# Row 0's x projection moved into the first stage, its biased copy to VectorE, fills first, flags loaded ahead of a row's states

**Profile.** How to read it: one execution, slowest core, us unless ns; L and a number is a source line. 1 busy time by engine, 2 the same in 40 slices (tenths; PEclk the granted TensorE clock), 3 DMA queues, 4 the chain that set the end, 5 groups by cost and what they waited for, 6 DMA issues and landing times.

```text
span 626.9 us, 5075 instructions
## 1 busy us (share of the span) xinstructions
PE 525.8 (84%) x1464; PEld 262.0 (42%) x1464; DVE 518.3 (83%) x524; ACT 341.1 (54%) x512; POOL 156.9 (25%) x126
## 2 busy tenths in 40 slices
PE   6999999347479977437998899899999789778996
PEld 5444444223247743313443343344444444555542
DVE  2999999759796759997565799999899999999443
ACT  3446534366956706584869665833571843632440
POOL 6000000202486712025615320000620033215210
PEclk8999999766575556568998899999999999997999
DMA  9200000000000000008000000000000000010103
GB/s 243 70 1 0 1 1 0 0 0 1 1 1 0 0 5 0 1 0 202 0 1 1 0 0 1 1 0 0 2 1 0 2 0 0 1 50 1 50 9 93
DMA packets 3749, 11.52 MB, mean 18 GB/s; under 512 B 412, under 2 KB 808, under 8 KB 3720
## 3 DMA queue, kind: packets, MB, share of 16 engines
q1 hardware_dynamic: 2960, 9.87, 5.9%
q10 hardware_dynamic: 760, 1.30, 0.8%
HBM read 8.02 MB, written 3.15 MB: 18 GB/s over the span
## 4 chain that ended last, share of the span: by engine, by line
PE 25%; DVE 22%; issue 4%; ACT 3%; DVEq 0%; ACTq 0%
DVE y L1747 11%; PE t_out_ps L1482 8%; PE t_ring L1473 5%; PE t_conv_ps L1542 2%; PE t_ring L1531 2%; DVE t_ema_h L1753 2%; DVE t_ema_w L1753 2%; PE t_conv_ps L1445 2%; PE t_conv_ps L1582 1%; DVE y L1715 1%; PE t_mean_ps L1451 1%; DVE u L1828 1%; PE t_conv_ps L1503 1%; PE t_out_ps L1460 1%; DVE y L1723 1%
## 5 line engine op out<-in xcount | busy, mean ns | idle before, releaser
L1747 DVE SCALAR_TENSOR_TENSOR y<-t_pad,inner_params,y 128x1024 f32<-128x1024 f32 x64 | 92.6, 1452 | 1.6
L1482 PE MATMUL t_out_ps<-y,inner_params 128*96 128x512 f32 x180 | 81.7, 604 | 2.9 <-DVE y L1731 1.8
L265 DVE SCALAR_TENSOR_TENSOR u<-c_pad,inner_params,u 128x1024 f32<-128x1024 f32 x64 | 82.2, 1284 | 2.2
L1542 PE MATMUL t_conv_ps<-t_pad,t_diag 128*128 128x512 f32 x144 | 62.6, 592 | 0.0
L1100 POOL TENSOR_TENSOR t_sum_y<-y 128x512 f32<-128x512 f32 x12 | 21.3, 1774 | 160.5 <-DVE y L1811 137.4
L196 PE MATMUL c_conv<-c_ten_pad,c_diag 128*128 128x512 f32 x128 | 55.9, 593 | 0.0
L1482 PEld LDWEIGHTS t_out_ps<-y,inner_params 128*96 128x96 f32 x180 | 29.4, 166 | 49.9 <-issue 47.4
L1531 PE MATMUL t_ring<-t_xn,model_params 96*128 96x512 f32 x96 | 44.5, 609 | 3.6 <-ACT t_pad L1238 2.2
L1473 PE MATMUL t_ring<-xz,model_params 96*128 96x512 f32 x96 | 43.7, 596 | 3.5 <-ACT t_gate L1228 3.5
L185 PE MATMUL c_ring<-xn,model_params 96*128 96x512 f32 x96 | 44.8, 625 | 0.9 <-ACT xn L382 0.9
L550 POOL TENSOR_TENSOR ssm_drive<-ssm_drive,ssm_dtu 128x528 f32<-128x528 f32 (+1 forms) x15 | 38.4, 2561 | 25.7 <-DVE ssm_drive L905 25.7
(11 more groups left out here) (191 smaller groups left out, 1029.2 us busy)
## 6 DMA issues: line engine op xcount, KB each, us to landing
u<-in_x SPq DMA_DIRECT2D x4, 768.0 KB, 9.8
xn<-in_x SPq DMA_DIRECT2D x3, 768.0 KB, 15.3
out<-u SPq DMA_DIRECT2D x3, 768.0 KB, 4.3
inner_params<-in_inner_params SPq DMA_DIRECT2D x1, 769.0 KB, 8.5
out<-u SPq DMA_DIRECT2D x2, 384.0 KB, 3.0
model_params<-in_model_params ACTq DMA_DIRECT2D x2, 288.0 KB, 8.2
xn<-in_x ACTq DMA_DIRECT2D x1, 384.0 KB, 5.3
xn<-in_x SPq DMA_DIRECT2D x1, 384.0 KB, 4.8
```

The lines of the kernel that those rows point to most:

```text
L265: dve.scalar_tensor_tensor(out, window, t.conv_w0[:, c, k:k + 1], out, ALU.mult, ALU.add).then_inc(taps_done[c], 1)
L1482: last = pe.matmul(place[:, m, :], w[:, k, m * MP:(m + 1) * MP], part(b, half, k), start=(k == 0), stop=(k == CT - 1))
L1542: last = pe.matmul(conv_ps[:, half, :, :], diag[:, k, :], pad[TEN][:, half * ROWS + di:(half + 1) * ROWS + di, dj:dj + WW], start=(k == 0) ...
L1747: dve.scalar_tensor_tensor(here, window, t.conv_w1[:, c, k:k + 1], here, ALU.mult, ALU.add).then_inc(taps_done[c], 1)
```

**Timings so far.**

| What | Value |
|---|---|
| device time, median of 3 runs | 630.81 us (628.39 to 631.09) |
| the profiled execution: its own time | 628.81 us |
| the profiled execution: its span | 626.9 us |
| busy: TensorE, VectorE, ScalarE, GpSimd | 525.8, 518.3, 341.1, 156.9 us |
| chain that ended last: TensorE, VectorE, issue, ScalarE | 25%, 22%, 4%, 3% of the span |
| busy from 122 to 128 us: TensorE, VectorE, ScalarE | 5.34, 3.43, 0.87 us |
| busy from 128 to 136 us: TensorE, VectorE, ScalarE | 3.07, 3.70, 6.61 us |
| mean granted TensorE clock, 122 to 128, 128 to 136, 136 to 157, 157 to 230 us | 0.56, 0.67, 0.58, 0.55 |
| mean granted TensorE clock from 284 us on | 0.97 |

**Task.**

```python
x = x + L0(group_norm(x))          # x is 4 images of 32 x 32 pixels, 192 channels
x = x + L1(group_norm(x))
# L0: xz = x @ W_in; x_val -> depthwise 3x3 conv + bias -> silu gives xv (384 channels); z is the gate
# four scans of xv: by rows, by rows backwards, by columns, by columns backwards. Each:
x_dbl = u @ W_x                                  # 384 -> 12 + 16 + 16
dt = softplus(x_dbl[..., :12] @ W_dt + b_dt)     # 12 -> 384
A = -exp(A_log); B_mat, C_mat = x_dbl[..., 12:28], x_dbl[..., 28:]
log_decay = cumsum(dt * A, axis=1); decay = exp(log_decay)
h = decay * cumsum(dt * B_mat * u / (decay + 1e-12), axis=1)      # for each of 16 states
y = (h * C_mat).sum(states) + u * D_param
# then layer norm of the sum of the four, * silu(z), @ W_out
# L1: projection, depthwise 3x3 conv, moving averages along both axes, layer norm, projection
```

**Modification.**

- Stage 1 ends with row 0's x projection. It runs tile by tile as the tiles of the last image get their SiLU, into two PSUM banks, one for the two image rows and one for the two image columns, so that one matmul has 256 columns instead of two of 128 (6 matmuls instead of 12). For this the PSUM banks of the first two stages become one tensor.
- ScalarE applies the last image's SiLU to tile 2 before tile 1, and VectorE adds the last tap of tile 2 between taps 4 and 5 of tile 1.
- In row 0's softplus the biased copy `pre` is made by VectorE, not by ScalarE.
- VectorE's fills at the start of stage 2 stand ahead of its work on `a_neg`.
- The flags are loaded into the three registers once, after the head and before the rest (before: one after the rest's first part, two at the row's end). ScalarE loads them before the logarithms of the head.

```diff
@@ -120,7 +119,9 @@
         stats, channel = sb("stats", [MP, NB, MT, 2, 6]), sb("channel", [MP, MT, NB, 2])
 ...
         spare = sb("spare", [1, 32])
-        ring, conv_ps, group_ps = psum("ring", [P, RING, NX]), psum("conv", [P, 2, ROWS, WW]), psum("group", [MP, MT, NB])
+        ring, conv_ps = t.banks[:, 0:RING, :], t.banks[:, 3:5, :].rearrange("p a (h w) -> p a h w", w=WW)
+        group_ps = t.banks[0:MP, 5, 0:MT * NB].rearrange("p (k b) -> p k b", k=MT)
+        row0_ps = t.banks[0:XD, 6:8, 0:2 * NB * TC]
         borders, diags, stats_done, channel_done = sem("borders"), sem("diags"), sem("stats_done"), sem("channel_done")
@@ -202,6 +203,14 @@
 ...
                     pe.matmul(conv_ps[:, 0, 0:P // WW, :], t.avg_inner[:, :], t.avg_inner[:, :], start=True, stop=True)
+
+            def project_row0(c):
+
+                here = dst[:, :, c, :, :]
+                edges = (here[:, :, 0:HH:HH - 1, :].rearrange("p b e w -> p e b w"), here[:, :, :, 0:WW:WW - 1].rearrange("p b h e -> p e b h"))
+                for axis in range(2):
+                    last = pe.matmul(row0_ps[:, axis, :], t.w_x[:, c, :], edges[axis], start=(c == ORDER[0]), stop=(c == ORDER[-1]))
+                return last
@@ -219,6 +228,12 @@
                 project(b)
 ...
                 convolve(b, 1)
+            pe.wait_ge(activated, len(VEC) * NB - 1)
+            project_row0(ORDER[0])
+            pe.wait_ge(finished, NB)
+            project_row0(TEN)
+            pe.wait_ge(activated, len(VEC) * NB)
+            project_row0(ORDER[-1]).then_inc(sems.row0_projected, 1)
@@ -298,8 +313,11 @@
             for b in range(1, NB):
 ...
                 convolve(b, 0, range(9))
-                convolve(b, 1, range(9))
+                if b < NB - 1:
+                    convolve(b, 1, range(9))
+            convolve(NB - 1, 1, range(0, 5))
             last_tap(NB - 1)
+            convolve(NB - 1, 1, range(5, 9))
@@ -362,6 +380,8 @@
                 if b < NB - 1:
 ...
                     pad_image(b + 1, TEN)
+                else:
+                    finish(b, TEN)
                 finish(b, 1)
@@ -392,12 +412,11 @@
             act.wait_ge(sems.fills, 5)
 ...
                 turn(b)
-            finish(NB - 1, TEN)
             act.wait_ge(w_dt_loaded, 16)
 ...
-def selective_scans(nc, t, u, y):
+def selective_scans(nc, t, sems, u, y):
@@ -424,9 +442,8 @@
         h_space, hc_space = sb("h", [P, CT * SEG * SW]), sb("hc", [P, CT * SEG * TP])
 ...
         top, flags = sb("top", [1, 3]), sb("flags", [1, 3], I32)
-        ps_y = psum("ps_y", [P, CT, SEG, TC])
-        ps_b, ps_c = psum("ps_b", [P, 2, NX]), psum("ps_c", [P, 2, NX])
-        ps_x = psum("ps_x", [P, NX])
+        ps_y = t.banks[:, 0:CT, :].rearrange("p k (s w) -> p k s w", w=TC)
+        ps_b, ps_c, ps_x = t.banks[:, 3:5, :], t.banks[:, 5:7, :], t.banks[:, 7, :]
@@ -498,30 +515,38 @@
         def a_column(v, k, n):
 ...
-        def rows(eng, head, rest):
+        def rows(eng, head, rest, within=False):
 ...
             eng.reg_mov(done, 0)
+
+            def load_flags(c, *wanted):
+                settle(eng, flags_ready, c + 1)
+                for place, register in wanted:
+                    eng.reg_load(register, flags[0:1, place:place + 1])
+
             with eng.Fori(0, rest_stop) as i:
                 c = eng.snap(i % HH)
-                head(c)
+                load = lambda: load_flags(c, (0, more_live), (1, rest_stop), (2, live_stop))
+                if within:
+                    head(c, load)
+                else:
+                    head(c)
+                    load()
                 rest(c, 0)
-                settle(eng, flags_ready, c + 1)
-                eng.reg_load(more_live, flags[0:1, 0:1])
                 with eng.If_ne(more_live, 0):
                     rest(c, 1)
-                eng.nop()
-                settle(eng, flags_ready, c + 1)
-                eng.reg_load(rest_stop, flags[0:1, 1:2])
-                eng.reg_load(live_stop, flags[0:1, 2:3])
                 eng.reg_alu(done, done, 1, ALU.add)
 ...
                     c = eng.snap(i % HH)
-                    head(c)
-                    settle(eng, flags_ready, c + 1)
-                    eng.reg_load(live_stop, flags[0:1, 2:3])
+                    load = lambda: load_flags(c, (2, live_stop))
+                    if within:
+                        head(c, load)
+                    else:
+                        head(c)
+                        load()
             eng.nop()
@@ -566,10 +591,16 @@
                 act.add_instruction(mybir.InstLoadActFuncSet(name=nc.get_next_instruction_name(), act_func_set_id=which))
 ...
             def copy_xd(i):
-                turns = lambda v, r: v.rearrange("p (d e s w) -> p d e s w", d=2, e=2, w=TC)[:, :, r, :, :]
-                act.wait_ge(xdbl_ready, i + 1)
-                act.activation(turns(xd_next[:, :], 0), turns(ps_x[0:XD, :], 0), ACT.Copy).then_inc(xd_copied, 1)
-                act.activation(turns(xd_next[:, :], 1), turns(ps_x[0:XD, :], 1)[:, :, :, ::-1], ACT.Copy).then_inc(xd_copied, 1)
+                turns = lambda v, r: v.rearrange("p d (e s w) -> p d e s w", e=2, w=TC)[:, :, r, :, :]
+                place = xd_next[:, :].rearrange("p (d n) -> p d n", d=2)
+                if isinstance(i, int):
+                    product = t.banks[0:XD, 6:8, 0:2 * NB * TC]
+                    act.wait_ge(sems.row0_projected, 1)
+                else:
+                    product = ps_x[0:XD, :].rearrange("p (d n) -> p d n", d=2)
+                    act.wait_ge(xdbl_ready, i + 1)
+                act.activation(turns(place, 0), turns(product, 0), ACT.Copy).then_inc(xd_copied, 1)
+                act.activation(turns(place, 1), turns(product, 1)[:, :, :, ::-1], ACT.Copy).then_inc(xd_copied, 1)
@@ -594,7 +625,6 @@
                 for k in range(CT):
 ...
                     act.activation(soft[:, k, :, :], ps_y[:, k, :, :], ACT.Abs, bias=t.b_dt[:, k:k + 1]).then_inc(abs_done, 1)
-                    act.activation(pre[:, k, :, :], ps_y[:, k, :, :], ACT.Identity, bias=t.b_dt[:, k:k + 1]).then_inc(pre_copied, 1)
                     act.wait_ge(abs_done, k + 1)
@@ -607,7 +637,7 @@
                     act.activation(here, here, ACT.Ln).then_inc(ln_done, 1)
 ...
-            def head(c):
+            def head(c, load_flags):
                 def tanh(k):
@@ -631,6 +661,7 @@
                 exponentials(c + 1)
 ...
                 act.activation(carry[:, 0, :, :], h0[:, :, :, TC], ACT.Copy).then_inc(saved[0], 1)
+                load_flags()
                 logarithms(c + 1)
@@ -688,7 +719,7 @@
             first_exponentials()
 ...
             act.wait_ge(a_steps, 6)
-            rows(act, head, rest)
+            rows(act, head, rest, within=True)
@@ -699,8 +730,8 @@
 ...
-                after(pe, xd_moved, i)
-                row = i if isinstance(i, int) else i % HH
+                pe.wait_ge(xd_moved, i)
+                row = i % HH
                 for r in range(NDIR):
@@ -773,7 +804,7 @@
                 add_up(last_job - 1)
 ...
-            project_x(0)
+            pe.sem_inc(xdbl_ready, 1)
             project_dt(0)
@@ -798,6 +829,8 @@
                 for k in range(CT):
 ...
                     if isinstance(i, int):
+                        dve.wait_ge(abs_done, k + 1)
+                        dve.tensor_scalar(pre[:, k, :, :], ps_y[:, k, :, :], t.b_dt[:, k:k + 1], None, ALU.add).then_inc(pre_copied, 1)
                         dve.wait_ge(exp_done, k + 1)
@@ -944,23 +977,23 @@
                         dve.wait_ge(rest_added, (2 * c + part) * NDIR + r + 1)
 ...
+            dve.memset(seg_mask[:, :], 1.0).then_inc(masked, 1)
+            dve.memset(decay0[:, :, :, 0], 0.0).then_inc(setup, 1)
+            dve.memset(decays[:, :, :, :, 0], 0.0).then_inc(setup, 1)
+            dve.memset(short_decays[:, :, :, :, 0], 0.0).then_inc(setup, 1)
+            dve.memset(cum[:, :, :, TC], 0.0).then_inc(setup, 1)
+            dve.tensor_scalar(half_ident[:, :], t.ident, 0.5, None, ALU.mult).then_inc(setup, 1)
+            dve.wait_ge(masked, 1)
+            dve.memset(seg_mask[:, 0:SEG * SW:SW], 0.0).then_inc(setup, 1)
             dve.wait_ge(a_exp, 1)
             dve.tensor_scalar(a_half[:, :, :], a_neg[:, :, :], -0.5, None, ALU.mult).then_inc(a_steps, 1)
-            dve.memset(seg_mask[:, :], 1.0).then_inc(masked, 1)
             dve.wait_ge(a_steps, 1)
             dve.tensor_scalar(a_neg[:, :, :], a_neg[:, :, :], -1.0, None, ALU.mult).then_inc(a_steps, 1)
-            dve.wait_ge(masked, 1)
-            dve.memset(seg_mask[:, 0:SEG * SW:SW], 0.0).then_inc(setup, 1)
             dve.wait_ge(a_steps, 2)
 ...
             dve.memset(carry[:, :, :, :], 0.0).then_inc(a_steps, 1)
-            dve.memset(decay0[:, :, :, 0], 0.0).then_inc(setup, 1)
-            dve.memset(decays[:, :, :, :, 0], 0.0).then_inc(setup, 1)
-            dve.memset(short_decays[:, :, :, :, 0], 0.0).then_inc(setup, 1)
```

(13 more changed lines are left out.)

**Effect.** About level: a run takes 0.44% less time than it did.

The kernel after takes 626.56 us (median of 20 runs, 623.37 to 628.89), the kernel before 629.75 us (median of 20 runs, 627.54 to 631.09). The ratio is 0.9956, with a 95% interval of 0.9941 to 0.9971: 0.44% faster, 2.8 us of 629.75 (0.0044 x 629.75). The profiled execution of the kernel after took 626.66 us and its span is 624.8 us, 2.1 us less than before. One run of an experiment further down, 633.66 us of the kernel with only the flags changed, was a disturbed one and is left out of that kernel's ratio.

What follows compares the result with a forecast made beforehand. Where the change acts, the kernel was taken as a serial chain with no engine full. Terms 3.8 + 0.9 + 1.3 - 0.5 = 5.5 us, off 630.8 us, gave 625.3 us, range 622.0 to 628.6.

Steps and rivals of the forecast that it cites:

- The projection moved: Way into the scan: with row 0's x projection in the first stage, the product's copy starts about 3.8 us earlier.
- Softplus of row 0: Row 0's softplus: ScalarE loses one 0.68 us copy per tile, VectorE takes it on; only 0.9 us gain counted.
- Flags: Between row 0 and row 1: flags loaded ahead of the states leave VectorE's 4.14 us wait; 1.3 us gain.
- ScalarE's loads ahead of the gate: Row 0's head: ScalarE loads flags before its logarithms, in front of the gate VectorE waits for; 0.5 us loss.
- Every later row waits for it: From row 0 to the kernel's end: all 5.5 us lie on the path, so the whole gain reaches the total.
- The strongest way to the other side: Way in: ScalarE's loads delay logarithms, stage closes later, TensorE's low clock differs; about 631.5 us; chance of slower 0.03.

**Why the prediction was right and where it missed.**

The forecast was 625.3 us, in a range of 622.0 to 628.6 us; 626.56 us was measured, 0.44% faster than before. The direction holds, but the gain is 2.8 us by the ratio where 5.5 us was counted. The forecast "faster by over 0.5%", to which I gave 0.78, did not come true by the ratio, though its interval (0.29% to 0.59% faster) reaches over that line. That the time came within 1.3 us of the forecast is in part luck: the 5.5 us were taken off 630.8 us, the median of three runs, and the kernel before measured 629.75 us over twenty. From there the same sum gives 624.2 us.

**Main cause of the measured outcome.** Up to the opening of the last stage the change gains 4.1 us (283.56 to 279.46 us). The x projection of row 0 off the way in brings 3.36 us, the softplus of row 0 takes back 0.6 us, since TensorE feeds it at its lower clock, and earlier loading of the flags brings 1.4 us. In the profiles the unchanged last stage then gives back 2.0 us of the lead (345.4 us against 343.3 us). Of these, 0.8 us go in its first 11 us: TensorE is at its lower level for 5.7 us after the opening instead of 4.1 us, and its first twelve matmuls take 8.35 us instead of 7.55 us. Another 1.0 us goes up to 170 us after the opening: the kernel before has two stretches of 3.4 us at the lower level there, the kernel after one of 6.8 us at a later place. With TensorE's gaps in that stage filled by matmuls nobody reads, in both kernels, the lower level was gone there and so was this 1.0 us (155.78 and 155.82 us, where the plain kernels took 158.15 and 159.12 us). The last 0.3 us are lost in the final 20 us and stay unexplained.

**The projection moved: 3.8 us counted, 3.36 us measured.** The mechanism was right, and the gain 0.4 us smaller than counted. The first stage's last matmuls took 1.93 us, 1.8 us was counted; the second stage's table load moved by 1.86 us (120.83 to 122.69 us) where I had counted 1.3 us. TensorE's four records start at 120.48 us, behind the last SiLU, and the stage closes when they end, so it closes 0.6 us later than counted; the copy of the product comes 3.36 us earlier instead of 3.8 us.

**Softplus of row 0: 0.9 us counted, 0.6 us lost.** This step failed, in two ways. First, I took the step projection at the pace of the kernel before, 3.07 us for six records. There TensorE had just run the x projection from 122.11 to 127.45 us, and the clock had risen at 127.3 us, so the step projection at 128.19 us began at 2.4 GHz. In the kernel after the clock fell at 117.9 us, after TensorE had idled for much of the time since 112 us, and it stayed at 1.2 GHz to 141.8 us. That the x projection in front had raised it before is argued, not shown: in the kernel with only the flags changed it also ran in front, and the clock was up from 125.4 to 128.8 us only. Six records took 5.48 us, and ScalarE had its first product 2.11 us after the first matmul started instead of 1.16 us: 0.95 us. That the clock did this and not the change of PSUM banks or of order is shown by the kernel before with only the flags changed: its way in is the old one, its step projection fell into the low clock too (5.47 us), and its head came 8.39 us after the step projection's start instead of 7.39 us: 1.0 us lost, with the biased copy still on ScalarE. Second, the biased copy's move was worth less than counted. With it back on ScalarE the stretch from the step projection to the head took 8.41 us instead of 8.00 us, at the same low clock: 0.41 us, not 0.9 us. The two together, 0.41 - 1.00, make the 0.6 us lost. At the upper clock the move was not measured: with ten matmuls added at the end of the first stage, to hold the clock up, it fell at 123.9 us all the same. ScalarE had three operations per tile at 1.67 us; VectorE now has three at 1.73 us per tile (its copies start at 127.64 and 129.37 us), beside a TensorE that delivers a tile in 1.71 us at its low clock. The long engine of the chain was exchanged, not shortened; that the 0.41 us come at the end of the last tile is argued from this, not shown.

The Trainium skill, page "TensorE: Matmul & The Clock Gate", section "What's actually happening", says that the array's clock knows two levels, chosen by how busy the array has been. All stretches here agree with the two levels: 0.5 or 1.0 was granted. It also says that the hardware watches on a rhythm of its own that a kernel's start does not reset. No run here shows that directly; it would fit that equal code met the low clock in one execution and not in another: the kernel before ran its step projection in 3.07 us, and in 5.33 us in the version whose added matmuls come only in the last stage.

**Flags: 1.3 us counted, 1.5 us measured.** Right. VectorE's idle ahead of row 1 fell from 4.14 to 2.61 us; with the flags changed alone to 2.43 us, with all but the flags 3.86 us. From the first drive to row 1's head the lead grew by 1.4 us. The rest, some 2.5 us in which nothing shown is waited for, stays, as forecast. The Trainium skill, page "Runtime: NRT & Kernel Launch", section "Instruction fetch mechanics", says that a taken branch to code that has not been fetched stalls the engine; no run here separates that from the loop's other work.

**ScalarE's loads ahead of the gate: 0.5 us lost counted, nothing measured.** With the flags changed alone, the first drive of state 1 comes 27.63 us after row 0's head, as before, and VectorE's wait for ScalarE's gate is 2.00 us in both. The whole change took 27.70 us there. The kernel with all but the flags took 26.85 us, but that is not what the loads cost: with them in their new place and the copy back on ScalarE it was 26.82 us.

**"Every later row waits for it", so all of the gain reaches the end.** This step failed, and it is the largest one. The lead reached the last stage (4.10 us at row 1's head, 4.10 us at the opening) and was not kept in it. Over eight kernels that have the same code in that stage (two of them with the added matmuls), it splits into four parts. The first ends where VectorE first subtracts a mean (294.14 us before, 290.83 us after), the second at a later such subtraction (452.29 and 449.95 us), the third at an addition of a moving average (504.39 and 502.03 us). Each part is given with the time at the lower clock in it; in the fourth all eight have one stretch of 6.8 us and the last few us of the span, and it is given without.

| Kernel | first: low, us | takes | second: low, us | takes | third: low, us | takes | fourth takes | stage |
|---|---|---|---|---|---|---|---|---|
| before | 4.1 | 10.58 | 2 x 3.4 | 158.15 | 0 | 52.10 | 122.5 | 343.3 |
| after, flags as before | 4.2 | 10.64 | 2 x 3.4 | 158.16 | 0 | 52.10 | 122.5 | 343.4 |
| after, warm-up matmuls on the way in | 5.0 | 11.02 | 6.8 | 158.94 | 3.4 | 52.08 | 122.7 | 344.8 |
| after, copy back on ScalarE | 5.4 | 11.20 | 3.4 | 155.36 | 0 | 52.09 | 122.5 | 341.2 |
| before, gaps filled | 5.6 | 11.31 | 0 | 155.78 | 0 | 52.10 | 122.3 | 341.5 |
| after | 5.7 | 11.37 | 6.8 | 159.12 | 3.4 | 52.08 | 122.8 | 345.4 |
| after, gaps filled | 5.7 | 11.38 | 0 | 155.82 | 0 | 52.07 | 122.7 | 342.0 |
| before, flags alone | 5.8 | 11.39 | 3.4 | 155.43 | 0 | 52.09 | 122.6 | 341.5 |

In the first part every us at the lower clock costs about 0.5 us, in all eight kernels; only there does the price follow the time. In the second, two stretches of 3.4 us cost the kernel before 2.4 us and one of 6.8 us costs the kernel after 3.3 us, against the same kernels with filled gaps, while the two kernels with one stretch of 3.4 us are as quick as the filled ones. In the third, 3.4 us at the lower clock cost nothing. For the second part the filled gaps are the test by intervention; for the other parts the table is only a pattern. It also says how little of the 4.8 us between the kernel after and the one with the copy back on ScalarE (621.76 us) is the copy: that edit loses 0.4 us where it acts, and its last stage is 4.2 us shorter.

The strongest way to the other side that I named had three parts. Of a delay by ScalarE's loads nothing shows at the gate, and the first stage did close later than counted, by 0.6 us. The third, TensorE meeting its low clock differently, is what happened above all, most of it in a part of the kernel of which I did not speak; it took about 2.8 us (1.0 on the way in, 0.8 and 1.0 in the last stage), not the whole gain.

What stays open: why a given gap brings the low clock in one kernel and not in the other, and why equal time at the lower clock costs 2.4 us at two places and 3.3 us at another.

**What to carry to other kernels.**

A lead gained early is not yet time saved. So compare, stage by stage, also the stages that the change does not touch, and beside each the granted clock. But don't take time at the lower clock for time lost: here a stretch of 3.4 us cost nothing and one of 6.8 us cost 3.3 us. Where the clock differs, an edit's own worth is read between two points around it, not from the total. Before an operation is moved between the engines of a pipeline, count the operations per tile on both: if the receiver then has as many as the giver had, little is gained, here 0.41 us.

**What the runs showed of the hardware that I had not expected.**

- Gaps of TensorE of about 2 us were followed by the lower clock: in the kernel before, TensorE idled 1.8 us up to 337.89 us and the clock fell at 338.9 us for 3.4 us. But an idle of 2.7 us up to 493.84 us in the same execution brought no fall. In the kernel after, the gap of 2.7 us at the same place of the program was followed by 3.4 us at the low clock.
- The same code of the last stage took 341.2 to 345.4 us in six kernels that differ only ahead of it, with medians of the whole between 621.76 and 629.75 us. The four runs of the kernel with the copy back on ScalarE (620.89 to 623.00 us) lie wholly below the twenty of the kernel after (623.37 to 628.89 us), though its edit loses 0.4 us where it acts, so repeating runs did not average this out. The twenty runs of one kernel also spread over 5.5 us, and a profile shows one of them: in the two shortest runs of the kernel after the mean granted clock was 0.872 and 0.875, in the profiled one 0.859.
- At the opening of the last stage, where TensorE comes out of 11 us of idling and starts twelve matmuls, the upper clock came 4.1 to 5.8 us after the opening, in eight kernels with the same code there. The part up to VectorE's first subtraction of a mean took 10.58 us at 4.1 us and 11.39 us at 5.8 us, and lay in between for the six others.
- Ten more warm-up matmuls at the end of the first stage held the clock up to 123.9 us instead of 117.9 us, and it then fell all the same, 2 us ahead of the step projection that was to profit.
